# Four tiles of every superstep from a transposed table on chip, their columns copied by VectorE and ScalarE

### Which function is being tuned?

```python
# N = 6250 nodes, D = 256, E = 206250 edges sorted by dst, 8 relations, 4 bases, float32
h = relu(layernorm(x))
W = einsum('rb,bio->rio', comp, basis)
msgs = einsum('ni,rio->nro', h, W)[src, edge_type]
agg = segment_sum(msgs, dst, num_segments=N)
z = gelu(agg + h @ loop_w + h_bias + h)
out = x + layernorm(z) * ln_gamma + ln_beta
```

### Which lines change?

h is also kept transposed on chip (`hT`: 128 partitions, two halves of the features, 6250 nodes). It is built in superstep 2: SyncE loads 49 blocks of 128 rows, TensorE transposes them, ScalarE copies them out. From superstep 3 to 23, four tiles (the last of groups 6, 7 and the last two of group 10) are no longer gathered. For each of their edges, VectorE or ScalarE copies the column of its source node, 128 partitions by two elements, from `hT` to `gT`, at an address from a register; a chunk is 32 such copies after 32 indices have been loaded into registers. VectorE has 6 chunks, one after each of groups 0 to 5; ScalarE has 10. TensorE transposes the four tiles back into rows, and VectorE copies those to the gather buffers. SyncE's tile becomes the last of group 8, in supersteps 3 to 23 only; the node tiles' transposes go to group 1. To make room, the gather buffers are nine instead of eleven: groups 9 and 10 use those of groups 3 and 4.

```diff
-    SP_TILE = (SG - 1, GT - 1)
+    COL0 = 3
+    BUILD = COL0 - 1
+    SP_TILE = (8, GT - 1)
+    COL_TILES = ((6, GT - 1), (7, GT - 1), (10, GT - 2), (10, GT - 1))
+    OFF_POOL = (SP_TILE,) + COL_TILES
     ROW_B = 4 * D
     LOADS = 32
-    assert LAST_G < SG
+    CHUNKS = P // LOADS
+
+
+    DVE_CHUNKS = [(0, c) for c in range(CHUNKS)] + [(2, 0), (2, 1)]
+    ACT_CHUNKS = [(1, c) for c in range(CHUNKS)] + [(2, 2), (2, 3)] + [(3, c) for c in range(CHUNKS)]
+    NDC, NAC = len(DVE_CHUNKS), len(ACT_CHUNKS)
+    STAGES = 5
+    GS = 9
+    BACK = 6
+    BLOCKS = -(-N // P)
+    BATCH = 10
...
+        hT_mem = sb("hT", [P, HALVES * N])
+        hT = hT_mem[:, :].rearrange("p (h n) -> p h n", n=N)
+        xc = [hT_mem[:, i * CR * D:(i + 1) * CR * D].rearrange("p (r d) -> p r d", d=D) for i in range(XS)]
+        late = XS * CR * D
+        gath_late = hT_mem[:, late:late + (SG - GS) * GT * D].rearrange("p (j t d) -> p j t d", t=GT, d=D)
...
+        gT = [early[:, i * D:(i + 1) * D].rearrange("p (h e) -> p h e", h=HALVES) for i in range(len(COL_TILES))]
+        stage_h = [early[:, i * D:(i + 1) * D] for i in range(STAGES)]
...
-        def pool_tiles(groups, j):
-
-            return tiles_in(groups, j) - (groups == SG and j == SP_TILE[0])
-
-        def gathered(groups, s, j):
-
-            if groups == SG or j == SP_TILE[0]:
-                return s * (16 * pool_tiles(SG, j)) + 16 * GT
-            return s * (16 * pool_tiles(SG, j)) + 16 * (GT - pool_tiles(SG, j) + tiles_in(groups, j))
+        def pool_tiles(s, j):
+
+            if isinstance(s, int) and s == S_LAST:
+                return tiles_in(LAST_G, j) if j < LAST_G else 0
+            if isinstance(s, int) and s < COL0:
+                return GT
+            return GT - len([1 for jr, _ in OFF_POOL if j == jr])
+
+        def gathered(s, j):
+
+            if isinstance(s, int):
+                return 16 * sum(pool_tiles(k, j) for k in range(s + 1))
+            upto = 16 * sum(pool_tiles(k, j) for k in range(COL0 + 1))
+            return (s - COL0) * (16 * pool_tiles(COL0, j)) + upto
+
+        def with_columns(s):
+
+            return not isinstance(s, int) or COL0 <= s < S_LAST
+
+        def rows_at(s, j):
+
+            if j < GS:
+                return gath[:, j, :, :]
+            if isinstance(s, int) and s == 0:
+                return gath_late[:, j - GS, :, :]
+            return gath[:, j - BACK, :, :]
...
+            def list_columns(s):
+
+                sp.dma_start(col_dve[0:1, 0:P], edges(s, COL_TILES[0], 0, P)).then_inc(s_colsd, 16)
+                sp.dma_start(col_dve[0:1, P:P + 2 * LOADS], edges(s, COL_TILES[2], 0, 2 * LOADS)).then_inc(s_colsd, 16)
+                sp.dma_start(col_act[0:1, 0:P], edges(s, COL_TILES[1], 0, P)).then_inc(s_colsa, 16)
+                sp.dma_start(col_act[0:1, P:P + 2 * LOADS],
+                             edges(s, COL_TILES[2], 2 * LOADS, 2 * LOADS)).then_inc(s_colsa, 16)
+                sp.dma_start(col_act[0:1, P + 2 * LOADS:2 * P + 2 * LOADS],
+                             edges(s, COL_TILES[3], 0, P)).then_inc(s_colsa, 16)
...
             def fetch_rows(s):
 
-                hold(sp, s_rnow, s * 16)
-                hold(sp, s_agg, s * SG)
+                hold(sp, s_rnow, (s - COL0) * 16 + 16)
...
+            def load_block(k):
+
+                if k >= STAGES:
+                    sp.wait_ge(s_hTp, k - STAGES + 1)
+                rows = block_rows(k)
+                sp.dma_start(stage_h[k % STAGES][0:rows, :], h_table[k * P:k * P + rows, :]).then_inc(s_hld[k % STAGES], 16)
...
+                for s in range(1, COL0):
+                    for q, rows in PAIR:
+                        sp_load_nt(sp, q, s * STEP - STEP + q * P, rows)
+                    for k in range(BLOCKS):
+                        if s == (BUILD - 1 if k < STAGES else BUILD):
+                            load_block(k)
+                    for q, rows in PAIR:
+                        sp_store_nt(sp, q, s - 1, s * STEP - STEP + q * P, rows)
+                    for q, rows in PAIR:
+                        sp.wait_ge(s_out[q], s * 16)
+                with sp.Fori(COL0, S_LAST) as s:
+                    list_columns(s)
                     list_rows(s)
                     for q, rows in PAIR:
                         sp_load_nt(sp, q, s * STEP - STEP + q * P, rows)
+                    hold(sp, s_agg, s * SG - SG + (SP_TILE[0] + 1))
                     fetch_rows(s)
...
                 for j in range(groups):
-                    hold(pool, s_agg, (s - 1) * SG + j + 1)
+                    if j >= GS:
+                        hold(pool, s_agg, s * SG + (j - BACK + 1))
+                    elif j + BACK in range(GS, SG) and not (isinstance(s, int) and s == 1):
+                        hold(pool, s_agg, (s - 1) * SG + (j + BACK + 1))
+                    else:
+                        hold(pool, s_agg, (s - 1) * SG + (j + 1))
                     if j == 0 or j == GT:
                         hold(pool, s_stage, s * 2 + (1 if j == 0 else 2))
-                    for t in range(pool_tiles(groups, j)):
+                    for t in range(pool_tiles(s, j)):
                         rows = REST_E if groups < SG and j == groups - 1 and t == LAST_T - 1 and REST_E else P
                         c = j * GT + t
-                        gather(h_table, gath[0:rows, j, t, :], src_now[0:rows, c:c + 1], s_gath[j])
+                        gather(h_table, rows_at(s, j)[0:rows, t, :], src_now[0:rows, c:c + 1], s_gath[j])
...
+            def turn_blocks(blocks):
+
+                for k in blocks:
+                    rows = block_rows(k)
+                    pe.wait_ge(s_hld[k % STAGES], 16 * (k // STAGES + 1))
+                    if k >= 2:
+                        pe.wait_ge(s_hTe, k - 1)
+                    for half in range(HALVES):
+                        last = nc.tensor.transpose(block_bank(k)[:, half * P:half * P + rows],
+                                                   stage_h[k % STAGES][0:rows, half * P:(half + 1) * P], ident[0:rows, 0:rows])
+                    last.then_inc(s_hTp, 1)
+
+            def turn_columns(i, place):
+
+                for half in range(HALVES):
+                    at = place * D + half * P
+                    last = nc.tensor.transpose(p_out[REST][:, at:at + P], gT[i][:, half, :], ident[:, :])
+                last.then_inc(s_tp, 1)
+
+            def turn_before(s, j):
+
+                if j == COL_TILES[0][0] - 1:
+                    hold(pe, s_cold, (s - COL0) * NDC + CHUNKS)
+                    turn_columns(0, 0)
+                if j == COL_TILES[1][0] - 1:
+                    hold(pe, s_cola, (s - COL0) * NAC + CHUNKS)
+                    hold(pe, s_ev, (s - COL0) * 3 + 1)
+                    turn_columns(1, 0)
+                if j == COL_TILES[2][0] - 1:
+                    hold(pe, s_cold, (s - COL0) * NDC + NDC)
+                    hold(pe, s_cola, (s - COL0) * NAC + NAC)
+                    turn_columns(2, 0)
+                    turn_columns(3, 1)
...
-                        if j == SETTLED + q * APART - 1:
+                        if j == (SETTLED + q * APART - 1 if isinstance(s, int) else 1):
...
+            def keep_blocks():
+
+                for k in range(BLOCKS):
+                    rows = block_rows(k)
+                    act.wait_ge(s_hTp, k + 1)
+                    nc.scalar.copy(hT[:, :, k * P:k * P + rows],
+                                   block_bank(k)[:, 0:D].rearrange("p (h r) -> p h r", h=HALVES)[:, :, 0:rows]
+                                   ).then_inc(s_hTe, 1)
+
+            def copy_columns(s, first, last):
+
+                if first == 0:
+                    hold(act, s_colsa, (s - COL0) * 48 + 48)
+                for n in range(first, last):
+                    i, c = ACT_CHUNKS[n]
+                    _, at = nc.values_load_multi_w_load_instructions(
+                        col_act[0:1, n * LOADS:(n + 1) * LOADS], engines=[mybir.EngineType.Activation], min_val=0,
+                        max_val=N - 1, skip_runtime_bounds_check_because="the copy that uses it checks its own bounds")
+                    for k in range(LOADS):
+                        e = c * LOADS + k
+                        done = nc.scalar.copy(gT[i][:, :, e:e + 1], hT[:, :, bass.ds(at[k], 1)])
+                    done.then_inc(s_cola, 1)
...
+                copy_columns(s, 0, 2)
                 act_copy_h(act, 0, s - 1, P)
+                act_copy_h(act, 1, s - 1, P)
+                copy_columns(s, 2, 8)
+                stage_half(s, 0, GT, after)
                 act_gelu(act, 0, s - 1, P)
                 act_affine(act, 0, s - 1, P)
-                act_copy_h(act, 1, s - 1, P)
+                copy_columns(s, 8, NAC)
                 act_gelu(act, 1, s - 1, P)
                 act_affine(act, 1, s - 1, P)
                 if after > GT:
-                    for j in range(GT, SG):
```

(189 more changed lines are left out.)

### Where does the old version spend its time?

One profiled execution on the slowest core, in us unless ns is written; L12 is line 12 of the kernel. 1 busy time (PEld: TensorE's weight loads), 2 busy tenths in 40 slices (PEclk: granted clock), 3 DMA queues, 4 the chain that ended last, 5 costly groups with the idle time before them and its releaser, 6 DMA issues.

```text
span 2007.9 us, 31481 instructions
## 1 busy us (share of the span) xinstructions
PE 1345.7 (67%) x7667; PEld 1233.2 (61%) x7667; DVE 854.9 (43%) x2485; ACT 348.1 (17%) x533; POOL 1505.7 (75%) x1611
## 2 busy tenths in 40 slices
PE   2377767766767677676675766757767667576677
PEld 1376656656666566665665666656656566566566
DVE  6875334344243343443524425334344253442433
ACT  5641111112011021111111201111111011020113
POOL 7777777777777777777777777777777777777775
PEclk9988878878788787787887878878778788787788
DMA  9634344343443443434434434344343443443433
GB/s 340 213 108 123 109 120 122 110 120 111 117 121 109 120 122 108 121 109 120 122 110 120 116 113 121 109 120 122 110 119 109 119 121 110 120 121 109 121 109 93
DMA packets 112699, 247.79 MB, mean 123 GB/s; under 512 B 31326, under 2 KB 59800, under 8 KB 112678
## 3 DMA queue, kind: packets, MB, share of 16 engines
q0 software_dynamic: 76256, 208.29, 36.0%
q1 hardware_dynamic: 35162, 32.87, 5.1%
q10 hardware_dynamic: 1260, 6.40, 0.8%
HBM read 234.62 MB, written 12.81 MB: 123 GB/s over the span
## 4 chain that ended last, share of the span: by engine, by line
POOL 62%; issue 22%; PE 8%; DMA 3%; DVE 2%; POOLq 1%; SPq 1%; ACT 1%; DVEq 0%; ACTq 0%
POOL gath L484 62%; PE p_sum L593 6%; DMA gath<-h_table,src_now 3%; PE p_out L546 1%; SPq L366 1%; DVE bn L870 0%; DVE bn_g L870 0%; POOLq L287 0%; DMA acc<-in_src 0%; PE p_out L539 0%; DVEq L1035 0%; DVE M L937 0%; POOLq L288 0%; PE p_out L537 0%; ACT xc L684 0%
## 5 line engine op out<-in xcount | busy, mean ns | idle before, releaser
L484 POOL DMA_INDIRECT gath<-h_table,src_now x1523 | 1440.0, 946 | 464.2 <-issue 454.7
L593 PE MATMUL p_sum<-M,gath 128*128 128x128 f32 x6448 | 1021.8, 332 | 543.9 <-DMA gath<-h_table,src_now 407.9
L593 PEld LDWEIGHTS p_sum<-M,gath 128*128 128x128 f32 x6448 | 982.8, 243 | 587.4 <-issue 343.1
L1029 DVE TENSOR_TENSOR acc<-acc,p_sum 128x256 f32 x269 | 113.1, 421 | 921.9 <-PE p_sum L593 919.0
L937 DVE TENSOR_TENSOR M<-here,p_wide 128x192 f32<-128x192 f32 x1076 | 309.0, 349 | 9.2
L546 PE MATMUL p_out<-basis_sb,acc 128*128 128x256 f32 (+1 forms) x784 | 205.9, 423 | 0.6 <-DVE acc L1029 0.6
L546 PEld LDWEIGHTS p_out<-basis_sb,acc 128*128 128x128 f32 (+1 forms) x784 | 172.1, 220 | 31.9 <-DVE acc L1029 0.8
L745 ACT CAST src_now<-srcT 128x36 int32 (+3 forms) x47 | 10.3, 219 | 819.7 <-DMA gath<-h_table,src_now 818.9
L926 DVE TENSOR_TENSOR here<-dloc,p_wide 128x192 f32<-128x192 f32 x269 | 93.6, 348 | 91.9 <-issue 91.9
L669 ACT ACTIVATE z_nt<-z_nt 128x256 f32<-128x256 f32 (+1 forms) x49 | 20.4, 417 | 462.8 <-DVE z_nt L836 462.8
L537 PE MATMUL p_out<-bias_sb,ones 1*128 1x256 f32 (+1 forms) x98 | 43.1, 527 | 79.6 <-ACT hT_nt L663 79.6
(11 more groups left out here) (96 smaller groups left out, 413.0 us busy)
## 6 DMA issues: line engine op xcount, KB each, us to landing
gath<-h_table SPq DMA_DIRECT2D x2944, 1.0 KB
gath<-h_table,src_now POOLq DMA_INDIRECT x1523, 2.8
xc<-in_x SPq DMA_DIRECT2D x8, 768.0 KB, 9.9
h_table<-xc ACTq DMA_DIRECT2D x8, 768.0 KB, 7.7
x_nt<-in_x SPq DMA_DIRECT2D x48, 128.0 KB
h_nt<-h_table SPq DMA_DIRECT2D x48, 128.0 KB
out<-y_nt SPq DMA_DIRECT2D x48, 128.0 KB, 2.0
gath<-in_x,src_now POOLq DMA_INDIRECT x66, 4.4
```

The lines of the kernel that those rows point to most:

```text
L484: pool.indirect_dma_start(to, None, table, bass.IndirectOffsetOnAxis(ap=index, axis=0)).then_inc(semaphore, 16)
L593: last = nc.tensor.matmul(p_sum[j % MS][:, half * P:(half + 1) * P], gath[:, j, t, half * P:(half + 1) * P], M[:, j % MS, t, :, :].rearran ...
L1029: nc.vector.tensor_tensor(window, window, p_sum[j % MS][:, 0:KB * WIN].rearrange("p (c w) -> p c w", c=KB), ALU.add).then_inc(s_flush, 1)
```

### What were the times without the change?

| what | value |
|---|---|
| time, median of 3 runs | 2009.5 us (2009.3 to 2009.55) |
| the profiled execution, its own time | 2009.61 us |
| its span in the trace | 2007.9 us |
| GpSimd (POOL) busy | 1505.7 us, 75% |
| TensorE (PE) busy | 1345.7 us, 67% |
| VectorE (DVE) busy | 854.9 us, 43% |
| ScalarE (ACT) busy | 348.1 us, 17% |
| granted TensorE clock, mean | 0.812 of full speed |

### What did the forecast say?

GpSimd's row gathers were taken to stay the bound, at 76.3 us a superstep: 82 gathers of 1.25 us, 102.5 us, off 2009.5 gives 1907 us. With a few us allowed for the build, 1918 us was predicted, range 1900 to 2130.

### Did it help?

Change in run time: -0.25%.

The changed kernel takes 2004.47 us (median of 10 runs, 2002.17 to 2007.44), the kernel before 2009.49 us: a ratio of 0.9975, with a 95% interval of 0.9966 to 0.9985. It is faster by 5 us, a quarter of a per cent, where 91 us were forecast.

A forecast was written before the change was run, and what follows sets the result against it.

The forecast's parts named there:

- The sum of what GpSimd gives up: GpSimd's gathers: 84 fewer in supersteps 3 to 23, two back earlier; 82 of 1.25 us, 102.5 us off, to 1907 us.
- The copy's price: ScalarE's column copies: a pace of 0.10 to 0.12 us for two elements, 5.5 to 6.1 us a chunk.
- named as the risk: ScalarE's ten chunks: at 0.15 us a copy, 7.1 us a chunk, superstep 91 us, about 2214 us; slower given 0.39.
- the 20 us we put down for the rest of its superstep: ScalarE's superstep beside ten chunks: about 20 us for shift, node tile, turning, groups 9 and 10; 75 to 81 us together.
- VectorE has some 67 us, and holds: VectorE's superstep: six chunks beside 32 us of other work, some 67 us, within GpSimd's 76.3 us.
- A few us: Build of the transposed table in superstep 2: should hide behind gathers already in flight, a few us allowed.

### Why was the prediction wrong?

The main cause: VectorE's sequence of a superstep with six chunks, 9 us of waits for TensorE and ScalarE included, takes some 79 us, more than the 76.3 us that 61 gathers need. So it replaced GpSimd as the bound and kept all but 1 us of the 5 us a superstep that the gathers gave up. The number that shows it: with only one in 32 of ScalarE's column copies kept the superstep was still 79.2 us, and with only one in 32 of VectorE's kept it fell from 80.3 to 76.8, and the kernel from 2004.5 to 1938.1 us.

- **The sum of what GpSimd gives up was right.** 82 gathers of 1.25 us, 102.5 us, to 1907 us, if GpSimd stays the bound. With only one in 32 of VectorE's copies kept and the build of the table replaced by as many stand-ins that build nothing, the kernel took 1909.4 us, with 76.26 us a superstep and GpSimd at 56% of the chain.
- **The copy's price was near, a little too high.** A column copy on ScalarE was estimated at 0.10 to 0.12 us and a chunk at 5.5 to 6.1; 32 copies took 3.12 us, 0.098 each, and a chunk 4.9 to 5.2 us from one start to the next. ScalarE, which was named as the risk, ended its ten chunks 68.6 us after the shift, 6.3 of them a wait for VectorE; in the 12.3 us that followed it waited for VectorE another 6.6. Whether the 20 us put down for the rest of its superstep would hold without these waits no run shows.
- **The step that failed: "VectorE has some 67 us, and holds".** It added the chunks to VectorE's 32 us of busy time in the kernel before, and put its waits outside the chunks at nothing. Together the two terms it had were large enough: the six chunks took 30.4 us a superstep (23.0 of copies and 7.4 of waits ahead of and between them) and the other work 33.2, together 63.6. But VectorE works in order, and 15.7 us of other waits came to that: 6.5 us at the head of the loop (3.7 before), 4.6 us for TensorE, which has a node tile's matmuls ahead of group 8, and 4.6 us for ScalarE's halves of the node tile, for the shift and for the turned columns. That makes 79.3 of the 80.3 us. VectorE's chunks also pushed the node tile's statistics behind the sixth chunk, where ScalarE waited for them 6.3 us in the superstep read.
- **There was no slack to move the work to.** With one of VectorE's chunks given to ScalarE the kernel took 2047.2 us and the superstep 82.3: ScalarE's last chunk ended 69.3 us after the shift, and TensorE waited for ScalarE's columns 6.8 us a superstep (1.4 in the changed kernel). At six and ten chunks ScalarE had hardly room for one more.
- **The build was mis-sized.** "A few us" were allowed for it behind GpSimd's lead. It moved the end of superstep 2 by 13.0 us (272.44, and 259.43 without it), and leaving it out took 11 us off the kernel. A lead hides a delay only if the engines behind it are faster than the one that leads, and they were slower.

Between the changed kernel and the run at 1909.4 us lie 95.6 us of span: 13.3 at the end of superstep 2 (272.44 and 259.12), 81 in the 20 supersteps of 80.29 and 76.26 us, and the small rest outside them. That is where the forecast gain went.

Two things stay open. With VectorE's copies left out but the build kept, the superstep was 76.84 us and the chain SyncE's; why SyncE's cycle kept up with 76.26 us in the run with stand-ins isn't settled. A part of it is that SyncE took 2.35 us (median) from its last store to its next list in the one and 1.96 in the other. And which engine's code has to lie where wasn't separated, as SyncE and ScalarE had their stand-ins in the same run.

### What carries over to other kernels?

Work taken off the bounding engine must be laid on the others as a sequence, not as busy time: walk each engine's superstep in order, with its waits for the others, its register loads and the turn of its loop, and compare that length with the new bound. When two engines hand results to each other inside the loop, extra work on one delays the other too, and moving a piece between them can cost more than it saves (2047.2 us for 2004.5). A one-time cost ahead of a loop is hidden only if the loop has slack behind the leading engine.

### What did the runs show of the hardware that was not expected?

The time of a loop changed with the code that stands ahead of it. Without the build's instructions the kernel with one column of 32 on VectorE took 1990.0 us, with stand-ins of the same number on SyncE and ScalarE 1909.4: a difference of 81 us, for instructions that run once. In the slower one SyncE needed 4.76 us from its last stores to the next list (2.01 in the other), ScalarE began its chunks 7.9 us after the end of the shift (5.2; medians of 21 supersteps), and the instruction queue carried 261 packets (180). The Trainium skill, in "Runtime: NRT & Kernel Launch", section "Instruction fetch mechanics", says that a taken branch to code outside the two pages that an engine holds makes it fetch the page before it goes on. The trace agrees as far as it goes: more instruction packets and a longer turn of the loop come together; the wait for one fetch is not in any view.

A longer loop body went with a longer wait at its head as well. The first instruction of VectorE's superstep waited 7.1 us in the changed kernel, with 192 copies in the loop, and 4.1 us with six, the loads of registers being the same:

```profile
822.71 0.35 DVE L1130 TENSOR_TENSOR here<-dloc,p_wide 128x192 f32<-128x192 f32 x1 [4.11 <-issue]
```

In the mean of 20 supersteps it was 6.5 and 3.8 us, so 2.7 us a superstep on the very engine that was the bound, beside the 3.8 us of each chunk's copies.
